# Second part of a two-block image kernel: the gated values transposed by VectorE in 32x32 blocks, and all w_in copies on ScalarE

### What does this kernel compute?

```python
x = x + _L1_conv_ref(_gn(x), w_in, dw_k, fft_filter, w_out)

# _L1_conv_ref, P = 8, dim = 32, hidden = 85
x = einsum('oc,bchw->bohw', w_in, x)                  # 32 -> 170 channels
xf = rfft2(patches_8x8(x)) * fft_filter               # per channel, per patch
x = irfft2(xf)
y = depthwise_conv_3x3(x, dw_k)                       # 170 channels
x1, x2 = y[:, :85], y[:, 85:]
g = gelu(x1) * x2                                     # "gated", 85 channels
return einsum('oc,bchw->bohw', w_out, g)              # 85 -> 32 channels
```

### What does the change do?

Four things change together. TensorE's identity transposes go, with the identity table, its load, and both copies out of PSUM banks 0 and 1. In their place DVE issues two transposes of 32x32 blocks for each step, from `gated` (SBUF) straight to `channels_first` (SBUF), 128 partitions x 512 each: one for channels 0 to 31 of a half, one for channels 12 to 43. The w_out tables become 128 rows high, with zeros where a block holds nothing new, and `w_out_step` issues 16 matmuls instead of 8, two for each output, which PSUM adds. It is issued in the same step as the transposes. The second w_in copy moves from DVE to ACT.

```diff
-        def w_in_copy(eng, copy, pair, k, v):
+        def w_in_copy(pair, k, v):
...
-            copy(o, i).then_inc(s_we[pair], 1)
+            nc.scalar.copy(o, i).then_inc(s_we[pair], 1)
...
-        def transposed_copy(eng, copy, x, k, v):
-
-            j, r = NW * k + v, slice(NV * x, NV * x + NT4)
-            eng.wait_ge(s_t, j + 1)
-            need(eng, s_wo, j - 1)
-            copy(ct[j % 2][r, :], ps[r, 0:2, :].rearrange("p a b -> p (a b)")).then_inc(s_te[x], 1)
...
             for k in range(B + 1):
                 for v in range(NW):
-                    if k < B:
-                        w_in_copy(act, nc.scalar.copy, 0, k, v)
-                    if k > 0:
-                        transposed_copy(act, nc.scalar.copy, 0, k - 1, v)
+                    for pair in range(2):
+                        if k < B:
+                            w_in_copy(pair, k, v)
...
-            def transposes(k, v):
-
-                j = NW * k + v
-                if v == 0:
-                    pe.wait_ge(s_m, 2 * NSETS * (k + 1))
-                need(pe, s_te[0], j)
-                need(pe, s_te[1], j)
-                for q in range(NQUAD):
-                    for i in range(2):
-                        for odd in range(2):
-                            n = NPQ * q + WSTEP * v + 2 * i + odd
-                            o = P * q + NV * i
-                            for x in range(2):
-                                r = half(x ^ odd)
-                                last = MM(ps[NV * x:NV * x + NT4, odd, o:o + NV], gt[r, :, n], ident[r, :], start=True, stop=True)
-                last.then_inc(s_t, 1)
...
+                pe.wait_ge(s_te, j + 1)
                 need(pe, s_r, j - 1)
...
+                t = ct[j % 2].rearrange("p (s n) -> p s n", s=2)
+                for b in range(2):
+                    for s in range(2):
+                        for q in range(NQUAD):
+                            o = ps[C * q:C * q + C, 2 + j % 2, 0:WSTEP * NV].rearrange("p (i b n) -> p b i n", i=WSTEP, b=2)[:, b]
+                            last = MM(o, wo[:, b, s, :], t[:, s, P * q:P * q + P], start=(s == 0), stop=(s == 1),
+                                      skip_group_check=True)
                 last.then_inc(s_wo, 1)
...
+            def transposes(k, v):
+
+                j = NW * k + v
+                if v == 0:
+                    dve.wait_ge(s_m, 2 * NSETS * (k + 1))
+                need(dve, s_wo, j - 1)
+                t = ct[j % 2].rearrange("p (s q i n) -> p s q i n", s=2, q=NQUAD, i=WSTEP)
+                for s in range(2):
+                    first = s * (NT4 - SB)
+                    g = gt[:, first:first + SB, :].rearrange("p t (q i) -> p q i t", q=NQUAD)[:, :, WSTEP * v:WSTEP * v + WSTEP, :]
+                    last = nc.vector.transpose(t[:, s], g)
+                last.then_inc(s_te, 1)
...
             for k in range(B + 1):
                 for v in range(NW):
-                    if k < B:
-                        w_in_copy(dve, TC, 1, k, v)
                     if k > 0:
-                        transposed_copy(dve, TC, 1, k - 1, v)
+                        transposes(k - 1, v)
+                    if k > 0:
                         if v > 0:
                             residual(k - 1, v - 1)
```

More of the change, by code:

```diff
@@ L1012, in filter_part @@
         s_m = sem("gated_done")
-        s_t = sem("transposed")
-        s_te = [sem(f"transposed_copied{i}") for i in range(2)]
+        s_te = sem("transposed")
         s_wo = sem("w_out_done")
@@ L1021, in filter_part @@
         NG = NPAIRC // 2
+        SB = 32
         GX = ([(slice(2 * j, 2 * (j + min(5, 32 - j)) - 1, 2), j, min(5, 32 - j)) for j in range(0, 32, 5)]
@@ L1093, in _ @@
                 sp.wait_ge(s_z, 1)
-                for odd in range(2):
-                    for x in range(2):
[L1096 to L1099, removed]
+                for h in range(2):
+                    n = min(NT4, HID - NT4 * h) - SB
+                    for b in range(2):
+                        o = NV * h + SB * b
+                        sp.dma_start(wo[o:o + SB, b, 0, :], w_out.rearrange("c o -> o c")[NT4 * h:NT4 * h + SB, :]).then_inc(s_ow, 16)
+                        o += 2 * SB - NT4
+                        sp.dma_start(wo[o:o + n, b, 1, :], w_out.rearrange("c o -> o c")[NT4 * h + SB:NT4 * h + SB + n, :]).then_inc(s_ow, 16)
             sp.dma_start(sel[:, :], select_c.ap()).then_inc(s_ow, 16)
-            sp.dma_start(ident[:, :], eye_c.ap()).then_inc(s_ow, 16)
             for r in range(3):
@@ L1129, in _ @@
             MS(ct[1][:, :], 0.0)
-            MS(wo[:, :, :], 0.0).then_inc(s_z, 1)
+            MS(wo[:, :, :, :], 0.0).then_inc(s_z, 1)
             pool.wait_ge(s_z, 1)
@@ L1307, in add_neighbours @@
                     last.then_inc(s_y, 1)
-            def transposes(k, v):
-                j = NW * k + v
-                if v == 0:
-                    pe.wait_ge(s_m, 2 * NSETS * (k + 1))
-                need(pe, s_te[0], j)
-                need(pe, s_te[1], j)
-                for q in range(NQUAD):
-                    for i in range(2):
-                        for odd in range(2):
-                            n = NPQ * q + WSTEP * v + 2 * i + odd
-                            o = P * q + NV * i
-                            for x in range(2):
-                                r = half(x ^ odd)
-                                last = MM(ps[NV * x:NV * x + NT4, odd, o:o + NV], gt[r, :, n], ident[r, :], start=True, stop=True)
-                last.then_inc(s_t, 1)
             def w_out_step(k, v):
                 j = NW * k + v
-                pe.wait_ge(s_te[0], j + 1)
-                pe.wait_ge(s_te[1], j + 1)
+                pe.wait_ge(s_te, j + 1)
                 need(pe, s_r, j - 1)
-                for odd in range(2):
-                    for q in range(NQUAD):
-                        o = ps[C * q:C * q + C, 2 + j % 2, 0:WSTEP * NV].rearrange("p (i s n) -> p s i n", i=2, s=2)[:, odd]
-                        last = MM(o, wo[:, odd, :], ct[j % 2][:, 512 * odd + P * q:512 * odd + P * q + P], start=True, stop=True)
+                t = ct[j % 2].rearrange("p (s n) -> p s n", s=2)
+                for b in range(2):
+                    for s in range(2):
[3 more added lines that the diff above has]
+                                      skip_group_check=True)
                 last.then_inc(s_wo, 1)
-            pe.wait_ge(s_ow, 16 * 6)
+            pe.wait_ge(s_ow, 16 * 9)
             for k in range(B + 1):
@@ L1344, in _ @@
                     if k > 0:
-                        transposes(k - 1, v)
-                        if v > 0:
-                            w_out_step(k - 1, v - 1)
-                if k > 0:
-                    w_out_step(k - 1, NW - 1)
+                        w_out_step(k - 1, v)
                 if k < B:
```

8 lines of the change are left out of this document (3 added, 5 removed).

### What did one profiled run look like?

The page is one execution under the profiler, slowest core; times in us unless marked ns, Lnnn a source line. Parts: engine busy times, 40 slices in busy tenths (PEclk is TensorE's granted clock), DMA queues, the critical chain, the costliest instruction groups (busy, mean ns, idle before and its releaser), DMA issues.

```text
span 3801.1 us, 192863 instructions
## 1 busy us (share of the span) xinstructions
PE 3188.2 (84%) x88198; PEld 2278.3 (60%) x88198; DVE 2054.9 (54%) x4198; ACT 1586.3 (42%) x2217; POOL 252.5 (7%) x274
## 2 busy tenths in 40 slices
PE   5699999999968888888888888888888888888887
PEld 4355555454536666666666666666666666666665
DVE  3365656566524555555555555555555555555554
ACT  1244434343423444444444444444444444444443
POOL 2011111111111000000000000000000000000000
PEclk9999999999976999999999999999999999999999
DMA  6677777787651333333333333333333333333332
GB/s 127 133 169 170 168 169 166 167 174 166 137 70 42 94 84 82 89 95 100 96 78 82 92 103 97 88 78 82 90 99 96 94 78 84 94 100 97 87 81 74
DMA packets 452132, 406.01 MB, mean 107 GB/s; under 512 B 404233, under 2 KB 404539, under 8 KB 447558
## 3 DMA queue, kind: packets, MB, share of 16 engines
q1 hardware_dynamic: 446092, 376.96, 43.0%
q10 hardware_dynamic: 5228, 16.70, 1.2%
HBM read 165.80 MB, written 78.16 MB: 64 GB/s over the span
## 4 chain that ended last, share of the span: by engine, by line
PE 53%; issue 7%; DVE 4%; ACT 3%; DMA 3%; ACTq 1%; SPq 0%; POOL 0%; POOLq 0%
PE ps L1323 12%; PE ps L1305 11%; PE ps L1255 9%; PE ps L1290 9%; PE ps L1273 7%; PE ps L1335 4%; DMA neighbours<-border 3%; DVE gated L1385 2%; ACT gelu L1189 2%; ACTq L1199 1%; DVE channels_first L1173 1%; ACT channels_first L1173 1%; DVE border L1165 1%; SPq L1054 0%; ACT border L1165 0%
## 5 line engine op out<-in xcount | busy, mean ns | idle before, releaser
L449 ACT ACTIVATE hidden<-ps,hidden_scale 128x576 f32<-128x576 f32 x512 | 351.2, 737 | 614.2 <-PE ps L554 614.2
L1385 DVE TENSOR_TENSOR gated<-gelu,ps 128x432 f32<-128x432 f32 (+1 forms) x512 | 290.1, 567 | 548.9 <-ACT gelu L1189 522.4
L1323 PE MATMUL ps<-ident,gated 64*44 64x64 f32 x18432 | 480.2, 246 | 89.8 <-issue 75.3
L1323 PEld LDWEIGHTS ps<-ident,gated 64*44 64x44 f32 x18432 | 425.3, 172 | 136.5 <-issue 90.5
L1165 ACT COPY border<-ps 128x432 f32<-128x432 f32 (+1 forms) x512 | 226.2, 494 | 635.3 <-PE ps L1273 215.5
L1290 PE MATMUL ps<-hidden_patches,channel_tables 64*64 64x144 f32 x11264 | 403.7, 287 | 96.1 <-DVE gated L1385 96.1
L1155 DVE COPY hidden_patches<-ps 128x704 f32<-128x704 f32 x288 | 390.3, 1355 | 160.1 <-PE ps L1255 154.9
L1273 PE MATMUL ps<-hidden_patches,channel_tables 64*64 64x144 f32 x11264 | 403.0, 287 | 86.8 <-DVE border L1165 85.2
L568 PE MATMUL ps<-hidden,taps 128*32 128x288 f32 x6144 | 436.3, 416 | 42.1 <-DMA taps<-conv_tables 27.4
L1155 ACT COPY hidden_patches<-ps 128x704 f32<-128x704 f32 x288 | 394.6, 1370 | 175.7 <-PE ps L1255 175.6
L1255 PE MATMUL ps<-w_in_t,x_normed 32*64 32x88 f32 x18432 | 404.0, 246 | 76.0 <-issue 66.0
(11 more groups left out here) (151 smaller groups left out, 1956.8 us busy)
## 6 DMA issues: line engine op xcount, KB each, us to landing
neighbours<-border SPq DMA_DIRECT2D x1024, 126.8 KB
taps<-conv_tables SPq DMA_DIRECT2D x192, 216.0 KB
x_image<-in_x_dram SPq DMA_DIRECT2D x128, 288.0 KB, 5.7
x<-x_image SPq DMA_DIRECT2D x128, 288.0 KB, 4.8
x_image<-x SPq DMA_DIRECT2D x384, 96.0 KB
out_dram<-x_image SPq DMA_DIRECT2D x384, 96.0 KB, 2.0
x_rows<-in_x_dram SPq DMA_DIRECT2D x512, 60.0 KB
neighbours<-border ACTq DMA_DIRECT2D x1024, 15.8 KB
```

Source lines behind the costliest of these rows:

```text
L449: A(hid[T % 3][:, 2 * h:2 * h + 2, :, 1:1 + W], ps1[:, 2 * h:2 * h + 2, 0:XB * W].rearrange("p c (k w) -> p c k w", k=XB), ACT.Relu, scale ...
L1323: last = MM(ps[NV * x:NV * x + NT4, odd, o:o + NV], gt[r, :, n], ident[r, :], start=True, stop=True)
L1385: TT(o, gl[odd][:, 0:n * NPC].rearrange("p (t m) -> p t m", m=NPC), ps[:, 2 * odd + 1, 0:n * NPC].rearrange("p (t m) -> p t m", m=NPC), AL ...
```

### How long did it take before?

| what | value |
|---|---|
| median of 3 runs | 3818.72 us (3818.24 to 3818.98) |
| profiled execution, its own time | 3803.13 us |
| its span, first to last instruction | 3801.1 us |
| mean granted TensorE clock | 0.977 of 2.4 GHz |
| TensorE matmul busy | 3188.2 us, 84% |
| DVE, ACT, POOL busy | 54%, 42%, 7% |

### What did the forecast say?

TensorE, busy for 84% of the span, was taken as the bound. 31 full phases A at 28.2 instead of 38.03 us (-304.7) and the last A (-3.3) take 308 from 3818.7: 3511 us, range 3470 to 3605 (80%).

### Faster or slower?

The edit saved 8.6% of the run time.

The changed kernel takes **3486.88 us** (median of 4 runs, 3479.22 to 3508.91), the kernel before on the same chip 3818.85 (4 runs, 3818.24 to 3820.83). The ratio is 0.914, interval 0.910 to 0.918. 3511 had been predicted, from 3470 to 3605. The profiled execution is the slowest of the four: 3508.91, span 3506.9, mean granted clock 0.952; the others, at 0.958, 0.963 and 0.962, took 3491.39, 3479.22 and 3482.37.

What follows compares the result with a forecast made beforehand.

Steps and rivals of the forecast that it cites:

- the full phases: The 31 full phases A: 28.2 us each instead of 38.03, 9.83 less, -304.7 us in all.
- the first A: Image 0's phase A, which has no transposes: ACT needs 25.7 us against 26.3, so no change.
- the last A: The last phase A, without w_in, becomes DVE's: 24.0 us against 27.3, -3.3.
- T: Time of one new DVE transpose in phase A: taken as 1.03 us, with bounds from 0.69 to 2.04.
- the lower bound of 0.69: DVE transpose in phase A: 512 x 1.04 + 155 ns gives 0.69 us if the scattered read costs nothing.
- Rivals 1 and 2: Phases A: T above 1.12 binds DVE, 3687 at 1.5, 15%; from T = 1.75 slower than before, 3998 at 2.04, 6%.
- 6.6 + 18 T: Length of a phase A in us where DVE's transposes bind, for T above 1.12; 33.6 at T = 1.5.
- Late blocks: TensorE in phase A: instruction blocks of about 128 matmuls that come late, mostly hidden behind ACT, 0.2 us a phase.
- rival 3: Phase A: late blocks not hidden, 0.38 us a step on top of ACT's 2.84, 3617 us or 3564 at half; 12%.
- ACT's step: ACT in phase A: two w_in copies of 1.37 us, each with a gap of 0.05, 2.84 us a step.
- The start of a phase: Phase A's start: w_out of step 0 waits for gates and two transposes until 3.32 us; ACT loses 1.5 once.
- rival 4: Phases A: TensorE's clock falls, a step takes 3.8 us and a phase 36.5, 3771 us in all; 4%.

Runs made afterwards that it cites:

- the contiguous read: The changed kernel with DVE's transposes reading 512 values in a row instead of 32 channels 576 bytes apart, output not the reference's: 3435.25 us, one run.
- the early transposes: The changed kernel with the first two steps' transposes of channels 0 to 31 issued before the gates of the last two sets: 3427.67 us, ratio to before 0.900.
- the filled one: The changed kernel with two extra unused full-width matmuls on TensorE ahead of the first w_out of each phase A: 3456.14 us, ratio to before 0.907.
- two lines in the other order: The changed kernel with pair 1's w_in copy back on DVE: 4585.78 us with the copy ahead of a step's transposes, 3607.96 us with it behind.

### Why was the prediction right?

The sum against the profiled run: predicted -308, measured 3803.1 - 3508.9 = -294.2. The 14 between them are

- **the full phases**, 28.64 instead of 28.2: +13.6;
- **the first A**, 27.4 instead of an unchanged 26.3: +1.1;
- **the last A**, from the first transposes (2 us ahead of its first w_out in the window above) 20.2 instead of 24.0: -3.8;
- **B and the rest**, predicted unchanged: +1.0 and +2.0.

On the medians it came out the other way, 3487 below 3511, since the 15.6 us from the profiled run to the median were carried over as if they were a constant. Of the changed kernel the profiled run is the slowest, 22 above the median.

**DVE's transposes.** T = 1.03 was taken from the w_in copy at the same distance, 1.028 was measured. The rule of the Trainium skill (Vector Engine (DVE) Microarchitecture Reference, section 3.8), that the 32x32 transpose sustains one element per cycle and lane, agrees with the contiguous read, if a cycle is the 1.04 ns that the gates pay for an element: 684 ns, the lower bound of 0.69. It does not hold for the scattered read of this kernel. The other page of the Trainium skill (Advanced Engine Details and Errata, section Memory Cachelines) says that a different 16-byte line at each access is slower, without a figure; the trace agrees, with 344 ns more for 512 elements, but no run shows that lines of 16 bytes are the reason. Rivals 1 and 2 fell with T. (Two slips of theirs had no effect: by the prediction's own terms DVE sets the step from T = 1.135, not 1.12, and 6.6 + 18 T reaches the forecast phase of 28.2 only at 1.2.)

**TensorE and the blocks.** "Issue" idle of 158 us became 11, and halving the matmuls brought back 200 with no other column to compute. Late blocks were put at 0.2 us a phase, and by rival 3 at 3.4 (9 x 0.38). The six phases at clock 1.00 average 27.18, 1.05 more than the two of them without an issue hole. With the early transposes, at clock 1.00 throughout, ten phases without issue holes average 25.4 and the other 21 26.2. So at 96 records a step the blocks are mostly hidden behind ACT, as forecast, but not as well: 26 us too little in the sum, if the six stand for all 31.

**ACT's step was mis-sized.** The mean of a record was taken as the cost of a copy and a gap of 0.05 put on top: 2.84 us a step. Copies in a row overlap, and where nothing comes late a step takes 2.65, waiting included. Two phases that nothing disturbs last 26.1 on average instead of 28.0 (the forecast without its 0.2 for late blocks): 58 us too much in the sum.

**The start of a phase.** w_out of step 0 was to begin 3.32 us after the phase and ACT to lose 1.5: 3.13 and 1.58 were measured. (The 0.13 for a semaphore in this sum stands in no row; in the trace of the kernel before, TensorE starts 0.055 us after the end of the DVE record that it waits for, and ACT 0.067 after TensorE's, in the median.) What was missed is the consequence. The step that failed is rival 4's: the clock was weighed for the phase as a whole ("the new A is at 80% or more, like B") and put at 4%, as all or nothing. The mean share was right and beside the point; the clock falls behind the hole at the start, for part of 25 of 31 phases, and costs 45 us in the sum. Its price for a step at the lower clock, 3.8, was right (3.91). Filling the hole or shortening it removes the falls. The three mistakes, 58 us too many and 26 and 45 too few, nearly cancel, and that was luck: the total was closer than its parts.

**The last A** was counted with 1.08 a transpose and 0.47 a residual in a row; overlap again makes it shorter.

What stays open: why the clock falls in one phase and not in the next. Ahead of the falls TensorE had idled for 1.9 us (25 of 31 phases), or for 1.06 and 0.36 (18 of 31), and nothing that I read in the records tells these phases from the others. The hole is not TensorE's first, either: two of 1.3 and 1.0 us stand in the last 7 us of the phase B ahead of it, in the kernel before and in the filled one too, where no fall follows at the start of a phase. So what is shown is that a third hole of 1.9 us, behind those two, brings falls; what it would do alone is not.

### What carries over to other kernels?

Price a strided instruction by a row with the same stride and type, whatever its operation; but take the cost of instructions in a row from start to start in the timeline, since records overlap and the mean of one overstates it, here by a tenth. When a change shortens what an engine has to do, look at where its first wait lands: a hole of 2 us at the start of a stage can lower TensorE's clock for the 3 to 14 us behind it, and a few useless matmuls, or the producer's first work moved ahead, pay for themselves. Before moving a copy to an idle engine, read what is queued behind it there: two lines in the other order made 4586 us of 3608.

### What was not expected of the hardware?

- The granted clock falls 2.7 to 4.8 us after a phase's start, around the end of a hole of 1.9 us, in 25 of 31, and stays low for 3.4 to 13.7 us, in which TensorE can be busy without a break (0.53 over 12.8 us); a step then takes 3.9 us instead of 2.65. The four runs spread over 30 us, and the lower the mean clock of a run (0.963 to 0.952) the longer its time; with the hole filled the spread is 15. How many falls the runs without a profile had is not known.
- Copies of 1.386 us follow each other every 1.25 us on ACT, and DVE's step of 3.78 us of records takes 3.35.
- Small matmuls can outrun their instructions: TensorE's issue holes lie 127 or 128 matmul records apart and end 1.19 to 1.61 us after a packet of 16384 bytes of the queue "instruction" has landed (426 holes of two kernels).
- Reading with a stride of 576 bytes costs a 32x32 transpose 0.67 ns an element (1028 against 684 ns for 512), the same as writing with that stride costs a copy: 1.70 against 1.04.
